# The seam between two layers of a fused FP32 block: the order of the first chunk's input tiles, its first two projections interleaved, and nine weight pieces' low halves computed on GpSimd

## The edit

- Chunk 0's eight tiles of `x1` are expanded, halved and used in the order 6, 7, 0, 1, 2, 3, 4, 5. On ScalarE the first relus and `x1_high` stand ahead of the last evictions of `v`, and the others between them; on VectorE `x1_low` is interleaved with the splits of pieces 2 and 3.
- TensorE does chunk 0's projections 0 and 1 together, tile by tile, and waits for each tile's low half and for the eviction of the bank it writes.
- The low halves of weight pieces 5 to 13 go from VectorE to GpSimd, each behind the gathers of the unit given in `SPLIT_AFTER`; pieces 5 and 6 are loaded ahead of the last store of `v`. The buffers `vb`, and `o2l0`, lie in other places.
- In chunk 0 `o2(1)` stands at q = 3 instead of 4 on ScalarE and at q = 3 instead of 5 on VectorE; the last part of the gather table is made at q = 3 and stored at q = 5 instead of ahead of the first projection; two units are consumed one step of q earlier.

```diff
@@ -85,6 +86,17 @@
 ORDER = (0, 5, 1, 6, 2, 7, 3, 8, 4)
+FIRST_K = (6, 7, 0, 1, 2, 3, 4, 5)
+FIRST_SPLIT = {0: 5, 1: 6, 2: 7, 3: 8, 4: 9, 6: 10, 7: 11, 8: 12, 9: 13}
+SPLIT_AFTER = {36: 5, 37: 6, 38: 7, 39: 8, 40: 9, 41: 10, 43: 11, 44: 12, 46: 13}
+def k_order(n):
+    return range(KIN) if n else FIRST_K
...
         for q in range(GROUPS):
-            n = min(UNITS, first + (2 * TAPS if c else 2 * TAPS - 1) * (q + 1) // GROUPS)
+            n = min(UNITS, first + max((2 * TAPS if c else 2 * TAPS - 1) * (q + 1) // GROUPS, 2 + q if c == 0 else 0))
...
-    VB = [m.put(f"vb{i}", [128, 2, 2, CMID], at=at) for i, at in enumerate([R3 + 36 * KB + 4 * KB * i for i in range(4)] + [R5 + 32 * KB, R5 + 36 * KB])]
+    VB = [m.put(f"vb{i}", [128, 2, 2, CMID], at=at) for i, at in enumerate([R3 + 40 * KB, R3 + 44 * KB, R5 + 32 * KB, R5 + 36 * KB, R3 + 48 * KB, R3 + 36 * KB])]
...
-    O2H0, O2L0 = (m.put(n, [128, KMID, NPX], f32r, at=R5 + at * KB) for n, at in (("o2h0", 0), ("o2l0", 11)))
+    O2H0, O2L0 = (m.put(n, [128, KMID, NPX], f32r, at=at) for n, at in (("o2h0", R5), ("o2l0", R2 + 32 * KB)))
...
-                    sp.wait_ge(x1l_done, KIN * (n - 1) + 4 * h + 4)
+                    sp.wait_ge(x1l_done, KIN * (n - 1) + (4 * h + 4 if n > 1 else 6 + 2 * h))
...
                     for t in range(TILES):
+                        if s == ALLC and t == TILES - 1:
+                            stage(5)
+                            stage(6)
                         store_v(s - 1, t)
...
-            for w in range(5, 2 + GROUPS):
+            for w in range(7, 2 + GROUPS):
                 stage(w)
...
+            def split_low(w):
+                pool.wait_ge(wh_done, w + 1)
+                pool.wait_ge(wl_done, w)
+                nc.gpsimd.tensor_tensor(weight_low(w), STAGE[stage_slot(w)][:], weight_high(w).bitcast(fp32), ALU.subtract).then_inc(wl_done, 1)
...
+                if u in SPLIT_AFTER:
+                    split_low(SPLIT_AFTER[u])
...
                 if w == 8:
-                    vb_all(act, 1)
+                    vb_wait(act, VB_LAST + 1)
+                if w == 9:
+                    vb_wait(act, VB_LAST + 2)
+                    vb_wait(act, VB_LAST + 3)
...
             def x1_pair(n, i):
-                for k in (2 * i, 2 * i + 1):
-                    act.wait_ge(xr_done, KIN * n + k + 1)
+                for at in (2 * i, 2 * i + 1):
+                    k = k_order(n)[at]
+                    act.wait_ge(xr_done, KIN * n + at + 1)
                     nc.scalar.activation(XF[:, k, :], XF[:, k, :], ACT.Relu, bias=BI3[:, k:k + 1]).then_inc(x1_done, 1)
+            def x1_high(n, k):
+                at = k_order(n).index(k)
+                if n and k < KIN - 1:
+                    act.wait_ge(k_done, (KIN - 1) * (n - 1) + k + 1)
+                elif n:
+                    act.wait_ge(mm_done, GROUPS * n)
+                elif at == 0:
+                    act.wait_ge(v_done, 5 * TILES * (ALLC - 1))
+                    act.wait_ge(yp_done, ALLC - 1)
+                    act.wait_ge(halo_l, halo_l_count(ALLC - 1))
+                elif at == 2:
+                    act.wait_ge(w3_done, KIN)
+                    act.wait_ge(op_done, ALLC)
+                    act.wait_ge(v_done, 5 * TILES * ALLC)
+                act.wait_ge(x1_done, KIN * n + at + 1)
+                nc.scalar.activation(X1H[:, k, :], XF[:, k, :], ACT.Copy).then_inc(x1h_done, 1)
             def store_x1(n, h):
-                act.wait_ge(x1_done, KIN * n + 4 * h + 4)
+                act.wait_ge(x1_done, KIN * n + 4 * h + 4 if n else 6 + 2 * h)
                 act.dma_start(d["x1"][n][:, 4 * h:4 * h + 4, :], XF[:, 4 * h:4 * h + 4, :]).then_inc(x1_out[h], 16)
             def w2_high(j):
...
                 if tiles:
                     v_evict(s - 1, 2)
-                if s >= ALLC:
-                    x1_pair(0, 2 * (s - ALLC))
                 f_gather(s, 5)
-                if s >= ALLC:
-                    x1_pair(0, 2 * (s - ALLC) + 1)
                 if tiles and s < ALLC:
                     v_evict(s - 1, 3)
                 if s == ALLC:
+                    x1_pair(0, 0)
                     split_high(2)
+                    x1_high(0, 6)
+                    x1_high(0, 7)
                     split_high(3)
                 if s == ALLC + 1:
-                    v_evict(ALLC - 1, 3)
-                    table()
+                    v_evict(ALLC - 1, 3, PARTS[1][:1])
+                    for i in range(1, KIN // 2):
+                        x1_pair(0, i)
+                        for k in FIRST_K[2 * i:2 * i + 2]:
+                            x1_high(0, k)
+                    v_evict(ALLC - 1, 3, PARTS[1][1:])
                 f_gather(s, 6)
-            def x1_high(n, k):
-                if n and k < KIN - 1:
-                    act.wait_ge(k_done, (KIN - 1) * (n - 1) + k + 1)
-                elif n:
-                    act.wait_ge(mm_done, GROUPS * n)
-                elif k == 0:
-                    act.wait_ge(w3_done, KIN)
-                    act.wait_ge(op_done, ALLC)
-                    act.wait_ge(v_done, 5 * TILES * ALLC)
-                act.wait_ge(x1_done, KIN * n + k + 1)
-                nc.scalar.activation(X1H[:, k, :], XF[:, k, :], ACT.Copy).then_inc(x1h_done, 1)
             def g_evict(j):
                 act.wait_ge(mm_done, 3 * j + 1)
                 at_least(act, ppg_done, j)
                 if j == 0:
-                    vb_all(act, 1)
...
-            for k in range(KIN):
-                x1_high(0, k)
             for h in range(2):
                 store_x1(0, h)
             split_high(4)
             for c in range(ALLC):
                 n = c + 1
                 for q in range(10):
-                    if n < ALLC and q == 4:
+                    if n < ALLC and q == (4 if c else 3):
                         o2(n)
-                    p_gather(c, q, True)
+                    if c:
+                        p_gather(c, q, True)
                     if q % 3 == 0 and KCP * c + q // 3:
                         t_evict(KCP * c + q // 3 - 1)
                     if q % 3 == 1:
                         g_evict(KCP * c + q // 3)
-                    if c == 0 and 5 + q < 2 + GROUPS:
-                        split_high(5 + q)
+                    if c == 0 and q == 5:
+                        table()
+                    if c == 0 and q in FIRST_SPLIT:
+                        split_high(FIRST_SPLIT[q])
+                    if c == 0:
+                        p_gather(c, q, True)
                     if n < ALLC and q >= 7:
                         x1_pair(n, q - 7)
                     p_gather(c, q, False)
...
             def residual_pair(n, i):
-                for k in (2 * i, 2 * i + 1):
-                    v.wait_ge(w3_done, KIN * n + k + 1)
+                for at in (2 * i, 2 * i + 1):
+                    k = k_order(n)[at]
+                    v.wait_ge(w3_done, KIN * n + at + 1)
                     v.wait_ge(xf_in[k // 4], 16 * (n + 1))
-                    nc.vector.scalar_tensor_tensor(out=XF[:, k, :], in0=expansion_bank(n, k)[:], scalar=SC3[:, k:k + 1], in1=XF[:, k, :],
+                    nc.vector.scalar_tensor_tensor(out=XF[:, k, :], in0=expansion_bank(n, at)[:], scalar=SC3[:, k:k + 1], in1=XF[:, k, :],
                                                    op0=ALU.mult, op1=ALU.add).then_inc(xr_done, 1)
+            def x1_low(n, k):
+                v.wait_ge(x1h_done, KIN * n + k_order(n).index(k) + 1)
+                nc.vector.tensor_tensor(X1L[:, k, :], XF[:, k, :], X1H[:, k, :].bitcast(fp32), ALU.subtract).then_inc(x1l_done, 1)
...
                 f_gather(s, 4)
-                if s >= ALLC:
-                    residual_pair(0, 2 * (s - ALLC))
                 if s == ALLC:
+                    residual_pair(0, 0)
+                    residual_pair(0, 1)
                     table_weights(3)
+                if s == ALLC + 1:
+                    residual_pair(0, 2)
+                    split_low(2)
+                    x1_low(0, 6)
+                    x1_low(0, 7)
                 if 2 <= s < ALLC:
                     offs(s - 2)
                 f_gather(s, 5)
                 if s % 4 == 3 and 7 <= s < ALLC:
                     table_entries((s - 7) // 4)
                 f_gather(s, 6)
-                if s >= ALLC:
-                    residual_pair(0, 2 * (s - ALLC) + 1)
-                if s == ALLC:
-                    table_entries(3)
                 if s == ALLC + 1:
-                    split_low(2)
                     split_low(3)
-            def x1_low(n, k):
-                v.wait_ge(x1h_done, KIN * n + k + 1)
-                nc.vector.tensor_tensor(X1L[:, k, :], XF[:, k, :], X1H[:, k, :].bitcast(fp32), ALU.subtract).then_inc(x1l_done, 1)
+                    residual_pair(0, 3)
+                    for k in FIRST_K[2:]:
+                        x1_low(0, k)
...
             v.wait_ge(sums_set, IMGS)
-            for k in range(KIN):
```

(62 more changed lines are left out.)

## The program it belongs to

```python
# layer 0
o = relu(bn1(conv1x1(x, w1)))                   # 1024 -> 256 channels
offset = conv3x3(o, w_off, b_off)               # 18 offsets for each pixel
o = relu(bn2(deform_conv3x3(o, offset, w2)))    # 9 taps, bilinear samples
x1 = relu(bn3(conv1x1(o, w3)) + x)              # 256 -> 1024 channels
# layer 1, three projections 1024 -> 512
t, p, g = Wt @ x1, Wp @ x1, Wg @ x1
att_k = sum over (c, h, w) of p_k * g           # k = 0, 1, 2: alpha_k * p ** k
y = sum over k of att_k * t_k
z = Wz @ y                                      # 512 -> 1024
out = (z - mean(z)) * rsqrt(var(z) + eps) * gn_w + gn_b + x1
```

## Baseline

| | |
|---|---|
| median of 3 runs | 2318.21 us (2314.96 to 2324.11) |
| profiled execution, its own time | 2321.78 us |
| span of its trace | 2320.0 us |
| PE (TensorE matmul) busy | 2219.7 us, 96% |
| DVE (VectorE) busy | 1589.5 us, 69% |
| ACT (ScalarE) busy | 1247.5 us, 54% |
| POOL (GpSimd) busy | 807.7 us, 35% |
| mean granted TensorE clock | 0.982 of full speed |

### One profiled run, no edit

The page is one execution under the profiler, slowest core; times in us unless marked ns, Lnnn a source line. Parts: engine busy times, 40 slices in busy tenths (PEclk is TensorE's granted clock), DMA queues, the critical chain, the costliest instruction groups (busy, mean ns, idle before and its releaser), DMA issues.

```text
span 2320.0 us, 29724 instructions
## 1 busy us (share of the span) xinstructions
PE 2219.7 (96%) x10190; PEld 1845.9 (80%) x10190; DVE 1589.5 (69%) x3216; ACT 1247.5 (54%) x2427; POOL 807.7 (35%) x706
## 2 busy tenths in 40 slices
PE   8999999999979999999999999999999999999980
PEld 7888888888868888888888887888888888887760
DVE  4222325766878898889888987988895235557766
ACT  6444444443455565556555665566654224447746
POOL 0100003443224665566566765766672000000000
PEclk9999999999989999999999999999999999999995
DMA  9998989999998998898888988988994121117989
GB/s 315 329 319 277 312 300 381 402 402 396 400 368 290 320 326 316 311 326 313 312 309 305 320 315 280 315 310 314 315 331 164 59 69 55 37 55 260 326 277 387
DMA packets 289720, 668.02 MB, mean 288 GB/s; under 512 B 27008, under 2 KB 101504, under 8 KB 283424
## 3 DMA queue, kind: packets, MB, share of 16 engines
q0 software_dynamic: 88048, 322.81, 39.9%
q1 hardware_dynamic: 172432, 262.64, 31.9%
q10 hardware_dynamic: 29088, 80.67, 9.3%
HBM read 435.52 MB, written 230.49 MB: 287 GB/s over the span
## 4 chain that ended last, share of the span: by engine, by line
PE 82%; DVE 7%; DMA 5%; ACT 3%; issue 1%; SPq 1%; POOL 0%; ACTq 0%; DVEq 0%
PE bank L196 22%; PE bank L197 22%; PE bank L198 22%; PE bank L1568 5%; PE bank L1569 5%; PE bank L1570 5%; DVE a L1080 2%; DMA xs<-x 2%; ACT z L1025 2%; PE bank L1587 2%; DVE z L1505 1%; DMA g<-vwide,tbl 1%; DMA xin<-in_x 1%; PE bank L1613 1%; DVE zst L1434 0%
## 5 line engine op out<-in xcount | busy, mean ns | idle before, releaser
L681 POOL DMA_INDIRECT g<-vwide,tbl x512 | 615.8, 1203 | 511.0 <-DVE a L1080 211.8
L196 PE MATMUL bank<-x1h,wlh 128*128 128x512 f32 x1536 | 602.5, 392 | 5.7 <-DVE x1l L1354 4.4
L198 PE MATMUL bank<-x1h,wll 128*128 128x512 f32 x1536 | 599.5, 390 | 1.0 <-issue 1.0
L197 PE MATMUL bank<-x1l,wlh 128*128 128x512 f32 x1536 | 599.4, 390 | 1.0 <-issue 1.0
L1080 DVE SCALAR_TENSOR_TENSOR a<-g,tbl,a 128x256 f32<-128x256 f32 x1224 | 530.6, 482 | 25.4 <-DMA g<-vwide,tbl 16.4
L708 ACT ACTIVATE g<-g,tbl 128x256 f32<-128x256 f32 x1008 | 426.7, 498 | 222.2 <-DMA g<-vwide,tbl 174.2
L196 PEld LDWEIGHTS bank<-x1h,wlh 128*128 128x128 f32 x1536 | 289.3, 188 | 65.2 <-issue 6.2
L198 PEld LDWEIGHTS bank<-x1h,wll 128*128 128x128 f32 x1536 | 289.2, 188 | 62.4 <-issue 1.8
L197 PEld LDWEIGHTS bank<-x1l,wlh 128*128 128x128 f32 x1536 | 289.5, 188 | 61.4 <-issue 2.1
L792 ACT ACTIVATE vb<-bank 128x512 f32<-128x512 f32 (+1 forms) x320 | 173.5, 554 | 190.2 <-PE bank L1570 146.5
L1568 PE MATMUL bank<-w2h,o1h 128*128 128x512 f32 (+1 forms) x640 | 236.9, 370 | 0.2 <-ACT vb L792 0.2
(11 more groups left out here) (180 smaller groups left out, 3210.2 us busy)
## 6 DMA issues: line engine op xcount, KB each, us to landing
vwide<-vb SPq DMA_DIRECT2D x256, 256.0 KB, 4.2
vwide<-vb SPq DMA_DIRECT2D x112, 512.0 KB, 4.2
xf<-in_x SPq DMA_DIRECT2D x32, 1024.0 KB
x<-xf ACTq DMA_DIRECT2D x32, 1024.0 KB, 6.0
out<-z SPq DMA_DIRECT2D x122, 256.0 KB, 4.5
xin<-in_x ACTq DMA_DIRECT2D x54, 512.0 KB
t<-ts ACTq DMA_DIRECT2D x64, 256.0 KB
tb<-t POOLq DMA_DIRECT2D x16, 1024.0 KB, 5.7
```

What stands on the lines that cost most here:

```text
L196: nc.tensor.matmul(out, wh, xh, start=first, stop=False)
L197: nc.tensor.matmul(out, wh, xl, start=False, stop=False)
L198: return nc.tensor.matmul(out, wl, xh, start=False, stop=last)
L681: pool.indirect_dma_start(slot[:].rearrange("p a c -> p (a c)"), None, d["vwide"][img], bass.IndirectOffsetOnAxis(ap=at[:, i, tap(u), 0:1] ...
```

## Measured

About level: a run takes 0.47% more time than it did.

The changed kernel took 2336.01 us in the median (2328.38 to 2345.82, 32 runs) against 2323.95 us for the kernel before in the same runs, a ratio of 1.0047 with a 95% interval of 1.0036 to 1.0059: some 11 to 12 us slower. Its profiled execution took 2334.78 us, with a span of 2333.0 us against 2320.0.

What follows compares the result with a forecast made beforehand. TensorE, busy for 96% of the span, was taken to set the end, so only its waits could be won: at most 17.3 us, 17 - 5 = 12 us net. From a median of 2318.2 this gave 2306 us, range 2299 to 2317.

Steps and rivals of the forecast that it cites:

- the two waits at the seam would go: TensorE's 4.4 us wait for the first projection's x1l nearly vanishes, 6 us; most of chunk 1's 8.0 us o2l wait goes.
- the 17.3 us: Most to be had from TensorE's x1l and o2l waits with slow matmuls behind: 4.4 + 2 + 8.0 + 1.9 + 1.0.
- given back to new waits: TensorE, reaching units that still need gathers about 16 us sooner, loses 4 to 5 us to o2l, x1l or weight pieces.
- nine subtractions at twice 1.22 us on GpSimd: Nine low-half splits moved from VectorE sit between GpSimd's gather issues, at perhaps twice 1.22 us each, an estimate without a row.
- The way named for the other side: GpSimd's splits hold up gathers by about 9 x 4 = 36 us against 17, time near 2335 us; chance of slower 0.09.

## Review

### Why the prediction was wrong

- **That the two waits at the seam would go, 6 us and most of 10: right.** At the seam, where the first phase ends and chunk 0's projections begin, the first projection's wait fell from 4.4 to 0.9 us, the one for chunk 1's o2 from 8.0 to nothing, and at 700 us of the span TensorE was 63 matmuls, 14 us, ahead.
- **That only 4 to 5 us of the 17.3 us in these waits and the slow matmuls behind them would be given back to new waits: the step that failed.** It was a guess that no row carried, and it took the two waits as delays of their own. In the changed kernel the 14 us won by 700 us are followed by 28 us lost. Even without the nine subtractions on GpSimd nothing is kept: with these back on VectorE and everything else changed, the kernel took 1.0006 of the time before (0.9983 to 1.003). The best arrangement that was run has the last four of the nine one or two units of gathers later on GpSimd; from the last matmul of the first phase to the first expansion of chunk 3 it took 202.5 us against 206.6 before, so 4.2 us of the 17 were kept. Why so little comes through was tried in the kernel before: with 63 matmuls (14.3 us) of TensorE's work in chunk 0 left out, the time from the first projection to the next chunk's expansion fell only from 44.0 to 43.2 us. TensorE waited instead, 7.5 us for a weight piece and 2.2 for the folded gathers. It is busy for 96% of the whole kernel, but behind the seam what feeds it sets the pace: the loads of twelve weight pieces through three stage tiles, the gathers, and ScalarE and VectorE that work all of these in one order. The 8.0 us wait was where this limit showed.
- **That nine subtractions at twice 1.22 us on GpSimd fit into those 4 to 5 us: right in the size, wrong in the cost.** They took 2.44 us each in the median. What the prediction left out of its sum is that each of them waits for a high half made by ScalarE, in a stream that must also issue the gathers that ScalarE needs first. How the cost divides between this wait and the subtraction behind it is settled only in part. With the subtractions left out and GpSimd made only to wait at the same nine places, the same stretch was 8.9 us shorter than in the changed kernel and 1.4 us longer than without the waits, in one trace of each. Yet the whole kernel took 1.0058 of the time before (1.002 to 1.0096). In the traced execution the extra time over the kernel without the waits lay almost all where nothing was edited, and why is open.
- **The way named for the other side, GpSimd holding up the gathers by more than TensorE gained, is the one that happened.** Its cost was taken as 9 x 4 = 36 us against 17 won, and its chance as 0.09. Those terms give 2337 us rather than the 2335 stated; 2336.01 was measured, and 28 us were lost after 14 won. The 4 us for each subtraction came from no row, so that the time was met is luck.
- **The main cause of the measured +0.47%:** GpSimd asks for the high half of weight piece 10 when no gather is in flight but the one whose product ScalarE must make first, and the same comes again at piece 12. A ring closes, GpSimd's subtraction, gather, landing, ScalarE's product, ScalarE's next high half, with 7.7 us for each unit of gathers (256 pixels and one tap) where 4.5 us are wanted. TensorE then waits 14.5 us for the residual sums that VectorE holds behind those units. With the last four subtractions moved one or two units later, all nine still on GpSimd, the wait fell to 5.1 us, the 180 us behind the seam gained 75 matmuls (17 us), and the ratio fell from 1.0047 to 0.9997 (0.9969 to 1.0025). The nine subtractions on GpSimd at the places of the change, put alone into the kernel before, gave 1.0031 (1.0003 to 1.0059).
- **What stays open:** which part of the supply is the tightest once the ring is gone. With the two 1 MB loads of x for the next chunk moved behind two weight pieces, a piece's high half began 7 us sooner and TensorE still waited 7.7 us. VectorE, busy for 56.52 of 60 us in that stretch, is a suspect: with the nine subtractions on GpSimd at the later places the stretch from the last tap to chunk 3 took 202.5 us, with the nine on VectorE 209.1, one execution each. No run took further work from VectorE.

The ring could have been read ahead from two tables of the changed kernel. `FIRST_SPLIT` with the units of each step gives the last unit that ScalarE multiplies ahead of each high half, 41 for piece 10 and 44 for piece 12, and `SPLIT_AFTER` gives the unit behind whose gather GpSimd asks for it: the same two.

### What to carry to other kernels

Before adding up waits of the busiest engine as a gain, ask what feeds it behind them: leave some of its work out, and if the waits grow by as much, they were the supply's limit and little is to be had by arriving sooner. When work moves into the in-order stream of an engine that prefetches, count for each piece how many transfers are in flight at the moment it may wait, beyond the one that the other engine must handle before it answers. Here none or one was slow and two was not, with the same work at both places; where a ring had closed, the work's own length came on top of each turn.

### What the runs showed of the hardware

- A subtraction of 128 x 1024 FP32 takes 2.44 us on GpSimd in the median (2.36 to 3.10 over nine) and 1.22 us on VectorE. The Trainium skill's page "GPSIMD Engine Reference", section "Engine selection", states about twice VectorE's time for elementwise operations with two inputs; the trace agrees.
- Of the loads of weight pieces (512 KB), those whose landing the view times took 6.4 to 6.6 us from issue to landing in the kernel before and 11.6 to 13.1 us in the changed one; the one issued at 669.71 us in the changed kernel took 15.32 us. In the kernel with the last four subtractions later this load was issued at 671.37 us and the high half made from it began at 686.11 us; with the two 1 MB loads of x moved behind it, at 666.88 and 678.78 us. The same views, before and changed:

```profile
DMA to landing us min/median/max: 6.4/6.6/6.6
```
```profile
DMA to landing us min/median/max: 11.6/12.4/13.1
```

- After a stop of 14.49 us TensorE's matmuls start 0.43 us apart for the first ten or so, and then 0.23 us apart, so this wait cost some 2 us more than its length; the window of 700 to 760 us shows a mean granted clock of 0.86. The 4.36 us and the 8.03 us wait of the kernel before cost as much behind them.

```profile
713.24 0.80 PE L208 MATMUL bank<-o2h,w3h 128*128 128x512 f32 x1 [14.49 <-DVE xf L1279]
713.83 0.63 PE L209 MATMUL bank<-o2l,w3h 128*128 128x512 f32 x1
714.26 0.63 PE L210 MATMUL bank<-o2h,w3l 128*128 128x512 f32 x1
```
